# First expert layer of a graph network: its PSUM banks handed out by role, and three unread products a group in place of six

**Profile.** The page is one execution under the profiler, slowest core; times in us unless marked ns, Lnnn a source line. Parts: engine busy times, 40 slices in busy tenths (PEclk is TensorE's granted clock), DMA queues, the critical chain, the costliest instruction groups (busy, mean ns, idle before and its releaser), DMA issues. The chain is left out here.

```text
span 3091.7 us, 49414 instructions
## 1 busy us (share of the span) xinstructions
PE 2061.1 (67%) x13355; PEld 1558.9 (50%) x13356; DVE 1801.1 (58%) x4427; ACT 1371.4 (44%) x3064; POOL 1556.3 (50%) x1492
## 2 busy tenths in 40 slices
PE   8999216565565565565656546956143599999998
PEld 5555104343343344343434435744132379999997
DVE  5422226566566566565666884455488686656565
ACT  4455215454454454554544123533044664444444
POOL 0066645666666666666661304443640145555554
PEclk9999557777877777877777557988555599999999
DMA  7577534444444444444441623566341162232332
GB/s 234 196 263 281 172 88 116 126 129 117 128 125 121 130 122 122 131 121 124 128 114 27 178 99 92 136 148 150 79 111 60 50 171 47 45 48 46 49 48 27
DMA packets 194691, 363.31 MB, mean 118 GB/s; under 512 B 52782, under 2 KB 127125, under 8 KB 187982
## 3 DMA queue, kind: packets, MB, share of 16 engines
q0 software_dynamic: 78160, 187.31, 26.6%
q1 hardware_dynamic: 106126, 171.10, 16.8%
q10 hardware_dynamic: 10240, 2.95, 0.4%
HBM read 246.22 MB, written 117.28 MB: 118 GB/s over the span
## 5 line engine op out<-in xcount | busy, mean ns | idle before, releaser
L834 POOL DMA_INDIRECT sum_ring<-h_tab,gnn_edge_row x880 | 832.5, 946 | 474.4 <-issue 245.2
L1107 PE MATMUL sum_bank<-sum_ring,sum_one_hot 128*128 128x264 f32 x1760 | 599.6, 484 | 231.6 <-DVE nodes_acc L971 156.4
L1107 PEld LDWEIGHTS sum_bank<-sum_ring,sum_one_hot 128*128 128x128 f32 x1760 | 387.5, 236 | 354.6 <-issue 289.2
L878 ACT ACTIVATE sum_one_hot_T<-sum_distance,sum_pick_unit 128x1024 f16<-128x1024 bf16 x110 | 126.3, 1148 | 637.1 <-remote 634.0
L2243 POOL DMA_INDIRECT out_dram<-moe_y,slots_nodes x112 | 193.9, 1731 | 259.9 <-ACT moe_y L2265 242.8
L964 DVE TENSOR_TENSOR sum_ring<-sum_ring,sum_bank 128x1024 f32<-128x1024 f32 x220 | 266.9, 1214 | 68.9 <-ACT sum_ring L906 67.9
L885 ACT ACTIVATE sum_distance_by_lane<-all_iota,gnn_minus_local 128x128 bf16<-128x128 f32 x880 | 267.4, 386 | 0.1
L2417 PE MATMUL moe_bank<-moe_w_high,slots_early 128*128 x896 | 245.1, 274 | 7.0 <-DVE moe_w_low L1745 7.0
L2417 PE MATMUL moe_bank<-moe_w_high,moe_hidden_low 128*128 x896 | 245.0, 273 | 0.0
L2417 PE MATMUL moe_bank<-moe_w_low,slots_early 128*128 x896 | 245.0, 273 | 0.0
L2234 POOL DMA_INDIRECT moe_tile<-normal,slots_rows x116 | 134.1, 1156 | 191.0 <-PEq L71 134.5
(11 more groups left out here) (451 smaller groups left out, 4672.2 us busy)
## 6 DMA issues: line engine op xcount, KB each, us to landing
h_tab<-rows_h_rows SPq DMA_DIRECT2D x49, 1056.0 KB
sum_local_rows<-local_tab SPq DMA_DIRECT2D x110, 256.0 KB
slots_stage<-in_L_ffn_W_dram SPq DMA_DIRECT2D x14, 1024.0 KB
sum_ring<-h_tab,gnn_edge_row POOLq DMA_INDIRECT x880
mask_tab<-rows_masks POOLq DMA_DIRECT2D x7, 1560.0 KB
sum_masks<-mask_tab SPq DMA_DIRECT2D x28, 390.0 KB
results<-moe_tiles SPq DMA_DIRECT2D x80, 128.0 KB
g_tab<-gnn_rows_out SPq DMA_DIRECT2D x49, 132.0 KB
```

The lines of the kernel that those rows point to most:

```text
L834: nc.gpsimd.indirect_dma_start(ring[:, t % (RING * ST), :], None, k.h_tab, bass.IndirectOffsetOnAxis(k.edge_row[:, t:t + 1], 0)).then_inc( ...
L1107: last = nc.tensor.matmul(sum_b[j][:, 0:W0], hot[:, m % 3, t, :], ring[:, m % RING * ST + t, :], start=(u == 0), stop=(u == G - 1))
```

**Starting point.**

| what | value |
|---|---|
| time, median of 3 runs | 3093.01 us (3085.73 to 3093.82) |
| the profiled execution's own time | 3093.5 us |
| span of the profiled execution | 3091.7 us |
| busy over the whole span: PE, DVE, ACT, POOL | 67%, 58%, 44%, 50% |
| mean granted TensorE clock over the whole span | 0.793 of full speed |
| first and last result matmul of the tile loop | 1890.7 and 2035.4 us |
| 1940 to 1960 us, inside the loop: PE, DVE, ACT, POOL busy | 17.47, 7.45, 10.11, 11.05 us of 20 |
| the same stretch: granted clock | 1.00 |

**Reference program.**

```python
def _L0_ffn_ref(x, router_w, router_b, W1, b1, W2, b2):   # E = 32, D = 256, H = 64
    xf = x.reshape(-1, D)                                 # 6250 nodes
    idx = jnp.argmax(xf @ router_w.T + router_b, axis=-1)
    h = jax.nn.relu(jnp.einsum('nd,ndh->nh', xf, jnp.take(W1, idx, axis=0)) + jnp.take(b1, idx, axis=0))
    out = jax.nn.relu(jnp.einsum('nh,nhd->nd', h, jnp.take(W2, idx, axis=0)) + jnp.take(b2, idx, axis=0))
    return out.reshape(x.shape)

x = x + _L0_gnn_ref(_layernorm(x), ...)
x = x + _L0_ffn_ref(_layernorm(x)[None], ...)[0]
```

**Change tried.** Banks 0 to 3 now hold the turned tiles of u = 0 to 3, banks 4 and 5 the hidden layers of even and odd tiles, banks 6 and 7 their results. A turn no longer waits for the addition of the group before, and a result no longer for the `column_rest` of another tile. A hidden layer now waits until ScalarE has read the hidden layer two tiles earlier, and a result until VectorE has read the result two tiles earlier; before, both distances were four tiles. The unread products are one ahead of the hidden layers and two ahead of the results. ScalarE, VectorE, GpSimd and SyncE keep their instructions and their order.

```diff
--- before.py
+++ after.py
@@ -1400,6 +1400,7 @@
         xn, xnT = space[:, 0:XN, :], space[:, XN:XN + 2, :]
         rw_n, rw = s.sb("router_natural", [E0, D]), s.sb("router", [P, DC, E0])
         rb = s.sb("router_bias", [P, E0])
+        x_bank, h_bank, y_bank = (lambda u: bank[u]), (lambda u: bank[4 + u % 2]), (lambda u: bank[6 + u % 2])
         w2 = s.sb("w2", [F0, E0, D])
         b1_n, b1, b2 = s.sb("b1_rows", [E0, F0]), s.sb("b1_T", [F0, E0]), s.sb("b2", [P, E0, D])
         x = b2[:, 0:AHEAD * CH, :].rearrange("p (n t) f -> p n t f", n=AHEAD)
@@ -1497,14 +1498,14 @@
 
             def columns(t, u):
                 x_ps.done(act, t)
-                nc.scalar.activation(xT[0][:, u, :], bank[2 * u + 1][:, D:2 * D], ACT.Copy, scale=XS).then_inc(x_hi.sem, 1)
+                nc.scalar.activation(xT[0][:, u, :], x_bank(u)[:, 0:D], ACT.Copy, scale=XS).then_inc(x_hi.sem, 1)
             for u in range(4):
                 columns(u, u)
             with act.Fori(0, T // 4) as i:
                 e = registers(nc, mybir.EngineType.Activation, route.expert[0:1, bass.ds(i * 4, 4)], E0 - 1)
                 for u in range(4):
                     h_ps.done(act, i * 4 + u)
-                    nc.scalar.activation(hT[:, u, :], bank[2 * u][0:F0, 0:P], ACT.Relu, bias=col(b1, e[u]), scale=1.0 / (XS * WS)).then_inc(h_ok.sem, 1)
+                    nc.scalar.activation(hT[:, u, :], h_bank(u)[0:F0, 0:P], ACT.Relu, bias=col(b1, e[u]), scale=1.0 / (XS * WS)).then_inc(h_ok.sem, 1)
                 for u in range(4):
                     columns(i * 4 + 4 + u, u)
                 for u in range(4):
@@ -1594,7 +1595,7 @@
 
             def column_rest(t, u):
                 x_hi.done(v, t)
-                nc.vector.scalar_tensor_tensor(xT[1][:, u, :], bank[2 * u + 1][:, D:2 * D], XS, xT[0][:, u, :], ALU.mult, ALU.subtract).then_inc(x_ok.sem, 1)
+                nc.vector.scalar_tensor_tensor(xT[1][:, u, :], x_bank(u)[:, 0:D], XS, xT[0][:, u, :], ALU.mult, ALU.subtract).then_inc(x_ok.sem, 1)
             for u in range(4):
                 column_rest(u, u)
             with v.Fori(0, T // 4) as i:
@@ -1604,7 +1605,7 @@
                 for u in range(4):
                     y_ps.done(v, i * 4 + u)
                     out_ok.slot(v, i, u)
-                    nc.vector.tensor_tensor(y[:, u, :], bank[2 * u + 1][:, 0:D], col(b2, e[u]), ALU.add).then_inc(y_add.sem, 1)
+                    nc.vector.tensor_tensor(y[:, u, :], y_bank(u)[:, 0:D], col(b2, e[u]), ALU.add).then_inc(y_add.sem, 1)
 
         @block.tensor
         def _(pe):
@@ -1651,36 +1652,35 @@
                 u = slot % 4
                 pe.wait_ge(tile_in[slot], (i + 1) * 16)
                 for c in range(DC):
-                    last = nc.tensor.transpose(bank[2 * u + 1][:, D + c * P:D + (c + 1) * P], taken(slot)[:, c * P:(c + 1) * P], k.ident[:, :])
+                    last = nc.tensor.transpose(x_bank(u)[:, c * P:(c + 1) * P], taken(slot)[:, c * P:(c + 1) * P], k.ident[:, :])
                 last.then_inc(x_ps.sem, 1)
 
-            def unread(m):
+            def unread(to, m):
 
                 for _ in range(m):
-                    nc.tensor.matmul(bank[0][:, P:2 * P], k.ident[:, :], k.ident[:, :], start=True, stop=True)
+                    nc.tensor.matmul(to, k.ident[:, :], k.ident[:, :], start=True, stop=True)
 
             def four(n, i, half):
 
                 e = registers(nc, mybir.EngineType.PE, route.expert[0:1, bass.ds(n, 4)], E0 - 1)
                 for u in range(4):
-                    h_ok.slot(pe, n + u)
+                    h_ok.slot(pe, n + u + 2)
                     if u == 0:
-                        unread(2)
+                        unread(h_bank(u)[:, P:2 * P], 1)
                     x_ok.done(pe, n + u)
                     for part, (pw, px) in enumerate(passes):
                         for c in range(DC):
-                            last = nc.tensor.matmul(bank[2 * u][0:F0, 0:P], col(w1[pw][:, c], e[u]), xT[px][:, u, c * P:(c + 1) * P],
+                            last = nc.tensor.matmul(h_bank(u)[0:F0, 0:P], col(w1[pw][:, c], e[u]), xT[px][:, u, c * P:(c + 1) * P],
                                                     start=(part == 0 and c == 0), stop=(part == 2 and c == DC - 1))
                     last.then_inc(h_ps.sem, 1)
                 for u in range(4):
-                    y_add.slot(pe, n + u)
                     turn(i + half, 4 * (1 - half) + u)
                 for u in range(4):
+                    y_add.slot(pe, n + u + 2)
+                    if u == 0:
+                        unread(y_bank(u)[:, D:D + P], 2)
                     h_ok.done(pe, n + u)
-                    if u == 0:
-                        unread(4)
-                    x_ok.done(pe, n + 4 + u)
-                    nc.tensor.matmul(bank[2 * u + 1][:, 0:D], hT[:, u, :], col(w2, e[u]), start=True, stop=True).then_inc(y_ps.sem, 1)
+                    nc.tensor.matmul(y_bank(u)[:, 0:D], hT[:, u, :], col(w2, e[u]), start=True, stop=True).then_inc(y_ps.sem, 1)
             for u in range(4):
                 turn(0, u)
             with pe.Fori(0, T // 8) as i:
```

**Effect.** Run time went up by 0.53%.

The changed kernel takes 3107.43 us (median of 10 runs), the kernel before 3093.16 us (median of its 10 runs beside them); the ratio is 1.0053, with a 95% interval of 1.0039 to 1.0066. One of the ten runs of the changed kernel took 3565.69 us at a mean granted clock of 0.60, and the ratio leaves it out. The change makes the kernel slower by about 0.5%, some 14 to 16 us.

The account below looks back on a forecast made before the run. TensorE set the loop's pace before; afterwards a chain through ScalarE and VectorE would. Its terms sum to 7.05 us; with late additions 7.8 us a group against 7.5, +6 us over 20 groups: 3099 us, range 3082 to 3117.

Parts of the forecast that it names:

- That TensorE would wait ahead of the third hidden layer: In the loop, TensorE would wait there for ScalarE's first hidden ReLU and be idle 1 to 2 us a group.
- the 0.87 us of unread products: In each loop group, TensorE makes three fewer unread products at 0.29 us each, 0.87 us less work.
- the 0.41 us wait for `column_rest`: TensorE's wait in each loop group of the kernel before, 0.41 us, which the change removes.
- slower by over 0.3%: Outcome for the whole kernel: time rises by more than 0.3%, chance 0.40.
- no change: Outcome for the whole kernel: time stays within 0.3%, chance 0.43.
- What the ReLU itself waits for: ScalarE's first hidden ReLU stands behind the previous group's last result ReLU and ScalarE's loop turn, 1.46 us in the row.
- The size: Over the loop's 20 groups, 7.8 us a group against 7.5, +6 us in all.
- The sum of the ring: One loop group from first hidden ReLU to the next, through TensorE, VectorE and ScalarE: 7.05 us in place of 6.8.
- third and fourth hidden layer: TensorE's two hidden layers after the wait for ScalarE in each group, put at 0.7 us together.
- from the last result ReLU to the next first hidden ReLU: End of each group on ScalarE, taken as its turn of the loop, 0.85 us.
- The late additions: VectorE additions that wait for transfers now hold results directly; a group was put at 7.8 us, above the 7.05 us sum.
- The clock: With TensorE idle 1 to 2 us a group, part of the loop may run below full clock; no time given.

**Why the kernel got slower, and where the prediction held and where it missed.**

**The main cause of the 0.5%.** The loop went from 7.53 to 8.58 us a group, 20 us in 20 groups, because two banks in place of four for the hidden layers, and two for the results, closed a ring through three engines. The third hidden layer of a group waits for ScalarE's first hidden ReLU; that waits for TensorE's signal that the first hidden layer of the same group is complete; TensorE makes that layer behind the results of the group before; and the third result waits for VectorE's first addition. With four banks TensorE had all four hidden layers and the turns to do before it needed that answer. TensorE stood 21.5 us ahead of hidden layers and 9.0 us ahead of results, both new. With the banks and their waits alone changed and all six unread products kept, the granted clock was 1.00 over 145 us of the loop, and the kernel was slower by a ratio of 1.0058 (1.0039 to 1.0077) with 8.4 us a group. With only the hidden layers put into two banks the ratio was 1.0102, with only the results in two banks 1.0033, and with only the unread products cut from six to three 0.9983.

**That TensorE would wait ahead of the third hidden layer: right.** The prediction held that the 0.87 us of unread products and the 0.41 us wait for `column_rest`, 26 us in all, would not be gained, since TensorE would come to wait for ScalarE ahead of the third hidden layer. The wait is there, up to 1.94 us at a time, and TensorE's two new waits came to (21.5 + 9.0) / 20 = 1.5 us a group, within the 1 to 2 us forecast. The predicted 3099 us had the right side of the kernel before, and 3107.43 us lies within its range of 3082 to 3117 us. The outcome that happened, slower by over 0.3%, was given a chance of 0.40, a little less than no change at 0.43.

**What the ReLU itself waits for: wrong.** The prediction had ScalarE's first hidden ReLU stand behind the last result ReLU of the group before and ScalarE's turn of its loop, and read 1.46 us in the kernel before as that turn. The row says that these 1.46 us ended with TensorE's hidden layer; ScalarE's own turn took 0.41 us where nothing else was waited for. In the changed kernel, too, the ReLU started 0.12 us behind TensorE's signal, and ScalarE had been ready 0.2 to 1.1 us before it. An estimate from the measured terms below: were ScalarE's order the only thing in the way, the ring would take 8.33 - 1.51 + 0.41 = 7.23 us, less than the 7.53 us before. On this estimate it is the late signal of a layer just made, and not ScalarE's order, that makes the two banks dear. With the hidden layers alone in two banks there are groups in which ScalarE's order did close the ring, behind a late store.

**The size: predicted +6 us, measured +14 to 16.** The sum of the ring, 7.05 us, was too small. At full clock the ring measured 8.33 us, with four more unread products a group, which filled TensorE's idle time without lengthening the ring. Term by term, forecast against measured:

| term | forecast | measured |
|---|---|---|
| first hidden ReLU to the third hidden layer | 0.5 us | 0.59 us |
| third and fourth hidden layer | 0.7 us | 1.11 us |
| turns, until the unread products start | 1.1 us | 0.93 us |
| two unread products | 0.6 us | 0.54 us |
| two results and the wait for the first addition | 1.25 us | 1.51 us |
| two results, last addition and its ReLU | 2.05 us | 2.14 us |
| from the last result ReLU to the next first hidden ReLU (forecast as ScalarE's turn of the loop) | 0.85 us | 1.51 us |

Two terms make up 1.07 of the 1.28 us. The third and fourth hidden layers were priced as work without a gap (0.35 us each) and took 1.11 us together. The fourth started 0.56 us behind the second ReLU's signal, where the third needed 0.22 us from the first's, so that ReLU was not what held it last. TensorE's sequencer rows name what did: the wait and register instructions of one hidden layer take it 0.6 us until it comes to the next layer's (from 1979.32 to 1979.92 us in the changed kernel), and right behind a wait they have not been done ahead. And the last term is the wait for TensorE's signal: 1.51 us here, and 0.77 and 1.44 us by turns in the changed kernel.

**The late additions: wrong.** The prediction put another 0.75 us a group on top of the ring, because additions that wait for a transfer would now hold results. In the changed kernel the trace puts none of the additions' 18.5 us of idle time on a transfer, where the kernel before had 16.0 us of such waits. That the slower loop gave the stores time to land is likely but was not tested. This error had the other sign: 7.05 + 0.75 = 7.8 us was forecast, and a correct ring with the same 0.75 us on top would have been 9.1 us, about 3125 us in all and outside the range. So it was partly luck that the measured time fell within it. The danger itself exists: with the hidden layers alone in two banks, one late store kept TensorE idle for 3.33 us.

**The clock: seen, but small.** The prediction said that idle time might take part of the loop below full clock and gave it no price. The clock did fall, to 1.2 GHz for 3.4 us in every second group, and the mean over 1900 to 2040 us went from 0.97 to 0.89. The Trainium skill, "TensorE: Matmul & The Clock Gate", "What's actually happening", has the gate go by how busy the array has lately been, with two levels only; the trace agrees, with 1.00 and 0.51 in neighbouring stretches. But the ring stays at 8.33 us without the fall, and in the changed kernel itself the rings took 8.2 to 8.3 us without it and 8.8 us with it, so it holds about 0.25 us a group, some 5 of the 20 us. Why so little: part of the ring is on ScalarE and VectorE, whose instructions took as long in either stretch (a hidden ReLU 0.36 us), and the wait for the first hidden layer's signal was the shorter one (ScalarE's gap 0.77 us in place of 1.44) right after a fall to half clock.

**What is left open.** With the hidden layers alone in two banks the loss (about 1.0%) is larger than with both kinds of banks cut (about 0.6%). The traces agree that late stores and a lower clock (0.85) are in it, but not why the pair does better; no run held the stores apart. Nor does any trace show why TensorE's signal for the first hidden layer comes as late as it does; no run changed what stands right ahead of that layer with all else kept.

**What to carry to other kernels.**

When a buffer is given fewer copies, don't ask only whether the old wait goes: follow the new wait through the other engines, and see whether it comes back to the engine that waits. If it does, the period is the sum around that ring, and each handover in it belongs in the sum. At each step take the wait that ended last from the row, by the name behind its arrow, and not the one that the fixed order of an engine suggests. And a wait for the answer to work that the same engine has only just issued exposes the whole way there and back, which a deeper buffer hides.

**What the runs showed of the hardware that was not expected.**

- TensorE's signal that the first hidden layer of a group was complete came late against the end that the trace models for its last matmul: by 1.5 and 0.5 us by turns in the changed kernel, and by anything from 0.0 to 1.6 us in the kernel before. The signals of the third layers in the changed kernel came within 0.02 us of theirs. ScalarE's first ReLU followed the late signal and not the matmul's end. What holds the signal is not shown.
- ScalarE's own turn of a loop that loads four register values took 0.41 us from one instruction's end to the next one's start, where nothing else was waited for.
- Where the unread products stand counted, and not their number alone (one profile of each kernel). Six a group, two ahead of the hidden layers and four ahead of the results, kept the granted clock at 1.00 for 145 us; six a group with three of them moved into the wait ahead of the third hidden layer left it at 0.90 over 150 us, for the same time per group within 0.1 us (8.4 and 8.5 us).
